# One gathered tile in 95 moved from GpSimd's queue to single row loads of SyncE, with a loop step of 24 batches in place of 8

## The edit

A step has 24 batches, and every ring and slot grows with it: 24 batches of rows, 12 batches of indices and features a slot, 6 pairs of keys. In every step but the first, tile 3 of batch 10 is left out of GpSimd's gathers. SyncE loads 16 source nodes at a time into registers from DRAM and issues one DMA per row, with the row's address from a register: 80 rows in the second half of the step before, 48 rows at the start of the step itself. ScalarE and VectorE wait for the four semaphores of these rows ahead of batch 10. SyncE loads the next indices once ScalarE has scaled the rows (`scaled`), where it waited for the gathers to land.

```diff
-UNROLL = 8
+UNROLL = 24
 LOAD = UNROLL // 2
+SYNC_U = 10
+EARLY = 80
+LOT = 16
...
+        def is_fetched(i, u):
+            return u == SYNC_U and (not isinstance(i, int) or i > 0)
...
         def landed(i, u, n):
+            if u == SYNC_U:
+                return 48 * i + 64
...
         def by_dma(i, u, last):
-            return tiles(u, last) - is_picked(i, u, last)
+            return tiles(u, last) - is_picked(i, u, last) - is_fetched(i, u)
...
+            def fetch(i, some):
+                for at in range(some.start, some.stop, LOT):
+                    sp.load(node_regs, sync_src[0:1, bass.ds(i * P + at, LOT)])
+                    if at == 0:
+                        sp.wait_ge(prods_done, UNROLL * (i - 1) + SYNC_U + 1)
+                    for k in range(LOT):
+                        node = sp.snap(node_regs[k], min_val=0, max_val=n_nodes - 1)
+                        sp.dma_start(rows[at + k:at + k + 1, SYNC_U, PICK_T, :],
+                                     x_rows[bass.ds(node, 1), :]).then_inc(fetched[(at + k) // NEAR], 16)
...
             def step(i, first, more):
                 free_edges(UNROLL * i)
                 load_edges(2 * i + 1, 1)
...
-                load_nodes_of(PAIRS * i + 4, 1)
-                for u in (3, 1, 0, 2):
-                    sp.wait_ge(gathered[u], landed(i, u, TILES))
+                load_nodes_of(PAIRS * i + PAIRS // 2 + 2, 1)
+                if not first:
+                    fetch(i, range(EARLY, P))
+                sp.wait_ge(scaled, UNROLL * i + LOAD)
                 load_src(2 * i + 2, 0)
                 free_edges(UNROLL * i + LOAD)
                 load_edges(2 * i + 2, 0)
...
                 if more or tail > LOAD:
-                    for u in (7, 5, 6, 4):
-                        sp.wait_ge(gathered[u], landed(i, u, TILES))
+                    fetch(i + 1, range(EARLY))
+                    sp.wait_ge(scaled, UNROLL * (i + 1))
                     load_src(2 * i + 3, 1)
...
             def scale_rows(i, u, last, n=TILES):
+                if is_fetched(i, u):
+                    for q in range(TILES):
+                        act.wait_ge(fetched[q], 16 * NEAR * i)
...
             def messages(i, u, n, last, first_of, between):
+                        if is_fetched(i, v):
+                            for q in range(TILES):
+                                dve.wait_ge(fetched[q], 16 * NEAR * i)
```

More of the change, by code:

```diff
@@ L91, in at_least, with build @@
         eng.wait_ge(sem, value)
-def build(nc, x_rows, x_cols, x_table, src, pick_keys, pick_src, dst, dst_first, first_cols, dst_rows, feat,
+def build(nc, x_rows, x_cols, x_table, src, sync_src, pick_keys, pick_src, dst, dst_first, first_cols, dst_rows, feat,
           sh, w1, b1,
@@ L107, in build @@
     n_steps = quarter // NODE_STEP
-    assert n_iters >= 4 and n_steps >= 4 and tail == 6 and 2 <= last_tiles < 2 * TILES
+    assert n_iters >= 4 and n_steps >= 4 and tail % 2 == 0 and tail > LOAD and 2 <= last_tiles < 2 * TILES
     assert nodes_pad == QUARTERS * n_steps * NODE_STEP >= n_nodes + WINDOW
@@ L112, in build @@
     picks = n_pairs - 1 - FREE
-    assert UNROLL == 8 and pick_src.shape[1] == picks and picks == PAIRS * (n_iters - 1)
+    assert pick_src.shape[1] == picks and 3 <= tail // 2 - 2 < 3 + PAIRS // 2
     assert pick_keys.shape[1] == (PAIRS * n_iters + 1) * P
@@ L165, in build @@
         first_nodes = sb("first_nodes", [P, P], I16)
-        node_slot = [sb(f"node_slot{s}", [P, 2, P], I16) for s in range(2)]
+        node_slot = [sb(f"node_slot{s}", [P, PAIRS // 2, P], I16) for s in range(2)]
         key_row = [sb(f"key_row{s}", [P, P], I16) for s in range(2)]
@@ L219, in build @@
         turn = sem("turn")
+        fetched = [sem(f"fetched{q}") for q in range(TILES)]
         zeroed = sem("zeroed")
@@ L279, in tiles, with picks_in_pair @@
             return (last_tiles + 1 - u % 2) // 2 if is_last_pair(u, last) else TILES
+        def picks_in_pair(w, last):
+            return not last or w <= tail // 2 - 2
         def is_picked(i, u, last):
             return u % 2 == 1 and (not isinstance(i, int) or i > 0 or u // 2 >= FREE) and not is_last_pair(u, last)
+        def is_fetched(i, u):
+            return u == SYNC_U and (not isinstance(i, int) or i > 0)
         def landed(i, u, n):
+            if u == SYNC_U:
+                return 48 * i + 64
             if u % 2 == 0:
@@ L341, in load_nodes_of @@
                 sp.dma_start(node_slot[s][:, :, :].rearrange("p k e -> p (k e)"),
-                             pick_keys[:, bass.ds((k - 1) * P, 2 * P)].broadcast_to([P, 2 * P])
+                             pick_keys[:, bass.ds((k - 1) * P, PAIRS // 2 * P)].broadcast_to([P, PAIRS // 2 * P])
                              ).then_inc(nodes_in[s], 16)
@@ L356, in free_edges @@
                 at_least(sp, msg_ready, n)
+            def fetch(i, some):
[7 more added lines that the diff above has]
+                                     x_rows[bass.ds(node, 1), :]).then_inc(fetched[(at + k) // NEAR], 16)
+            node_regs = [sp.alloc_register(f"node{k}") for k in range(LOT)]
             def step(i, first, more):
@@ L369, in step @@
                 load_edges(2 * i + 2, 0)
-                sp.wait_ge(keys_found, PAIRS * i + 3)
-                load_nodes_of(PAIRS * i + 6, 0)
+                sp.wait_ge(keys_found, PAIRS * i + PAIRS // 2 + 1)
+                load_nodes_of(PAIRS * i + PAIRS + 2, 0)
                 if more or tail > LOAD:
-                    for u in (7, 5, 6, 4):
-                        sp.wait_ge(gathered[u], landed(i, u, TILES))
+                    fetch(i + 1, range(EARLY))
+                    sp.wait_ge(scaled, UNROLL * (i + 1))
                     load_src(2 * i + 3, 1)
@@ L381, in _ @@
             if tail > LOAD:
+                fetch(n_iters - 1, range(EARLY, P))
                 free_edges(UNROLL * (n_iters - 1))
@@ L484, in pick_part @@
                 r, w = PAIRS * i + u // 2, u // 2
-                if u % 2 == 0 and (not first or w > 0) and (not last or w == 0):
+                if u % 2 == 0 and (not first or w > 0) and picks_in_pair(w + 1, last):
                     pick(r, w % 2, range(SOME_LOWS, LOWS))
-                if u % 2 == 1 and not last:
+                if u % 2 == 1 and picks_in_pair(w + 2, last):
                     pick(r + 1, (w + 1) % 2, range(0, SOME_LOWS))
@@ L643, in step @@
                             one_hot(i, u)
-                        if not last and u % 2 == 0:
+                        if u % 2 == 0 and picks_in_pair(u // 2 + 2, last):
                             key_distances(PAIRS * i + u // 2 + 1, (u // 2 + 1) % 2)
-                        if not last and u % 2 == 1:
+                        if u % 2 == 1 and picks_in_pair(u // 2 + 2, last):
                             distant_masks(PAIRS * i + u // 2 + 1, (u // 2 + 1) % 2)
@@ L864, in picks_before @@
                 w = u // 2
-                if u % 2 == 1 and (not first or w > 0) and (not last or w == 0):
+                if u % 2 == 1 and (not first or w > 0) and picks_in_pair(w + 1, last):
                     multiply_pick(PAIRS * i + w)
@@ L869, in picks_after @@
                 w = u // 2
-                if u % 2 == 1 and (not first or w > 0) and (not last or w == 0):
+                if u % 2 == 1 and (not first or w > 0) and picks_in_pair(w + 1, last):
                     sum_pick(i + (u + 2) // UNROLL, PAIRS * i + w, (u + 2) % UNROLL)
[L872 to L876, removed]
+                if u % 2 == 1 and picks_in_pair(w + 3, last):
+                    k, slot, at = PAIRS * i + w + 2, w // (PAIRS // 2), w % (PAIRS // 2)
+                    if at == 0:
+                        dve.wait_ge(nodes_in[slot], 16 * i + 16)
+                    find_keys(node_slot[slot][:, at, :], k, w % 2)
                     compare_keys(k, w % 2)
@@ L1064, in layouts @@
     group_first = dst.reshape(batches // 2, 2, TILES, P)[:, 0, :, 0]
+    sync_src = src.reshape(batches, TILES * P)[SYNC_U::UNROLL, PICK_T * P:]
     highs = -(-n // KEYS)
@@ L1088, in layouts @@
         "src": src.reshape(batches * TILES, P).T,
+        "sync_src": sync_src.reshape(1, -1),
         "pick_keys": pick_keys.reshape(1, -1).view("<i2")[:, ::2],
```

## The computation

```python
h = jax.nn.relu(edge_feat @ W1 + b1)
w = (h @ W2 + b2).reshape(e, 4, MUL, MUL)
s_e, v_e = s[src], v[src]                      # the gather
m0 = ALPHA * (einsum('ei,eio->eo', s_e * sh0, w_000) + C110 * einsum('eim,em,eio->eo', v_e, sh1, w_110))
m1 = ALPHA * (einsum('ei,em,eio->eom', s_e, sh1, w_011) + einsum('eim,eio->eom', v_e * sh0, w_101))
out = segment_sum(concat(m0, m1), dst) + self_term
return layernorm(x + out)
```

## Baseline

| | |
|---|---|
| median of 3 runs | 3470.95 us (3468.35 to 3472.86) |
| the profiled execution, its own time | 3470.98 us |
| its span | 3468.8 us |
| granted TensorE clock | 0.998 |
| TensorE matmul busy | 3170.5 us, 91% |
| VectorE busy | 3229.2 us, 93% |
| ScalarE busy | 2712.5 us, 78% |
| GpSimd busy | 2598.5 us, 75% |
| hardware DMA queue (SyncE's): packets, MB | 118532, 80.49 |
| software DMA queue (GpSimd's): packets, MB | 87584, 45.02 |

### One profiled run, no edit

One profiled execution on the slowest core, in us unless ns is written; L12 is line 12 of the kernel. 1 busy time (PEld: TensorE's weight loads), 2 busy tenths in 40 slices (PEclk: granted clock), 3 DMA queues, 4 the chain that ended last, 5 costly groups with the idle time before them and its releaser, 6 DMA issues.

```text
span 3468.8 us, 97172 instructions
## 1 busy us (share of the span) xinstructions
PE 3170.5 (91%) x24279; PEld 1956.7 (56%) x24279; DVE 3229.2 (93%) x8266; ACT 2712.5 (78%) x9783; POOL 2598.5 (75%) x2741
## 2 busy tenths in 40 slices
PE   6999999999999999999999999999999999999997
PEld 3555555555555555555555555555555555555554
DVE  9999999999999999999999999999999999999997
ACT  6887777777777777777777777777777777777776
POOL 7777777777777777777777777777777777777774
PEclk9999999999999999999999999999999999999999
DMA  4111111111111111111111111111111111111111
GB/s 111 35 34 34 34 34 34 34 34 35 34 34 34 34 32 34 34 34 34 35 34 34 34 34 35 34 34 34 34 35 34 34 34 31 34 34 35 34 34 40
DMA packets 206136, 125.73 MB, mean 36 GB/s; under 512 B 107711, under 2 KB 180228, under 8 KB 205956
## 3 DMA queue, kind: packets, MB, share of 16 engines
q0 software_dynamic: 87584, 45.02, 9.6%
q1 hardware_dynamic: 118532, 80.49, 9.0%
HBM read 123.69 MB, written 1.60 MB: 36 GB/s over the span
## 4 chain that ended last, share of the span: by engine, by line
PE 23%; DVE 21%; POOL 21%; issue 17%; DMA 15%; DVEq 2%; POOLq 1%; SPq 0%; ACT 0%; ACTq 0%
POOL rows L414 21%; DMA rows<-x_rows_dram,src_slot 13%; PE pick_ps L477 9%; DVE prod L807 5%; PE w_ps L447 5%; PE win_ps L460 5%; DVE prod L797 5%; DVE win_sum L898 2%; DVE prod_s L785 2%; DMA src_slot<-src_dram 2%; PE w_ps L441 2%; DVE sum_s L814 2%; PE hid_ps L432 2%; DVE inputs L792 1%; PE pick_ps L496 1%
## 5 line engine op out<-in xcount | busy, mean ns | idle before, releaser
L414 POOL DMA_INDIRECT rows<-x_rows_dram,src_slot x2737 | 2598.3, 949 | 836.9 <-issue 728.8
L593 ACT ACTIVATE inputs<-rows,sh_slot 128x32 f32<-128x32 f32 x3125 | 747.8, 310 | 716.4 <-DMA rows<-x_rows_dram,src_slot 688.5
L477 PE MATMUL pick_ps<-x_high,masks 128*128 128x384 f32 (+1 forms) x3104 | 1143.1, 368 | 0.0
L477 PE MATMUL pick_ps<-x_low,masks 128*128 128x384 f32 (+1 forms) x3104 | 1057.3, 341 | 0.0
L460 PE MATMUL win_ps<-prod,onehot 128*32 128x360 f32 x6250 | 636.0, 477 | 220.2 <-issue 145.1
L447 PE MATMUL w_ps<-w_sb,hidden 64*128 64x256 f32 x6250 | 805.8, 377 | 0.3 <-ACT hidden L581 0.3
L601 ACT ACTIVATE dist<-cst,dst_sb 128x32 f32<-128x32 f32 x3125 | 737.3, 308 | 9.4 <-DVE general L978 9.4
L797 DVE TENSOR_TENSOR prod<-w_ps,inputs 128x768 f32<-128x768 f32 (+1 forms) x782 | 740.6, 947 | 0.0
L477 PEld LDWEIGHTS pick_ps<-x_high,masks 128*128 128x128 f32 x3104 | 582.0, 188 | 280.4 <-issue 277.9
L447 PEld LDWEIGHTS w_ps<-w_sb,hidden 64*128 64x128 f32 x6250 | 604.2, 189 | 61.1 <-ACT hidden L581 0.8
L477 PEld LDWEIGHTS pick_ps<-x_low,masks 128*128 128x128 f32 x3104 | 584.3, 188 | 2.1
(11 more groups left out here) (71 smaller groups left out, 2206.7 us busy)
## 6 DMA issues: line engine op xcount, KB each, us to landing
feat_slot<-feat_dram SPq DMA_DIRECT2D x196, 256.0 KB
rows<-x_rows_dram,src_slot POOLq DMA_INDIRECT x2737
node_slot<-pick_keys_dram SPq DMA_DIRECT2D x195, 64.0 KB
sh_slot<-sh_dram SPq DMA_DIRECT2D x196, 32.0 KB
src_slot<-src_dram SPq DMA_DIRECT2D x196, 8.0 KB
y_sb<-x_table_dram SPq DMA_DIRECT2D x1, 1664.0 KB, 10.5
dst_sb<-dst_dram SPq DMA_DIRECT2D x4, 392.0 KB, 6.6
acc<-x_cols_dram SPq DMA_DIRECT2D x1, 1200.0 KB
```

The source lines that it names most:

```text
L414: pool.indirect_dma_start(out=rows[:, u, t, :], out_offset=None, in_=x_rows, in_offset=bass.IndirectOffsetOnAxis(ap=src_slot[u // LOAD][:, ...
L477: mm = pe.matmul(pick_ps[:, 0:some * ROW], masks[s][:, low, :], table[:, low, 0:some, :].rearrange("p h c -> p (h c)"), start=low == 0 and ...
L593: op = act.activation(inputs[:, u % 2, t, 0:ROW], rows[:, u, t, :], ACT.Copy, scale=sh_slot[u // LOAD][:, u % LOAD, t, 0:1])
```

## Timing with the edit

Change in run time: -1.0%.

The kernel takes 3434.32 us (median of 4 runs, 3433.92 to 3435.43) against 3470.44 us before (4 runs as well, one more than in the table above): 36 us less, a ratio of 0.9899 with a 95% interval of 0.9887 to 0.9911. The profiled execution took 3434.06 us, its span 3432.2 us, at a granted clock of 0.986 (0.998 before).

The account below looks back on a forecast made before the run. GpSimd's gapless gather queue was taken to bound the kernel: 2737 gathers at 1.25 us are 3421 us, with 33 us after the last. Taking off 32 gathers, 40 us, gave 3471 - 40 = 3431 us, range 3424 to 3490.

Parts of the forecast that it names:

- GpSimd paces, and 32 gathers fewer are 40 us: GpSimd's gapless gather queue: one tile fewer in each step but the first, 32 gathers at 1.25 us, 40 us saved.
- The row loads fit on SyncE: SyncE, each step: 128 row loads take 67 us and 8 register loads 22 us, 89 of 104 us.
- the 2.7 us: SyncE's register load from DRAM: estimated at 2.7 us at most, 8 a step making 22 us.
- The price of 0.7 us a row or more: SyncE's register-addressed rows: a step takes 112 us, 7 over before, ending at about 3695 us; chance of slower 0.24.
- The longer step saves nothing by itself: Loop of 24 batches and deeper ring of rows: no saving of their own, since GpSimd shows no gap.
- VectorE can win back 40 us of its waits: VectorE: must recover 40 of its 158 us idle ahead of the product on gathered rows, if rows come sooner.
- the 158 us: VectorE's idle time ahead of the product on gathered rows, taken as about all it could win back.

## Review

### Why the prediction was right

**GpSimd paces, and 32 gathers fewer are 40 us: shown, the size a little less.** The forecast took the gain from GpSimd's gapless queue at 1.25 us a gather, 3431 us in all; measured were 3434 us, 36 us less than before (ratio 0.9899, 0.9887 to 0.9911). GpSimd's last gather ends 36.4 us earlier, and the 33 us from there to the end of the span are unchanged. When GpSimd gathered all 2737 tiles again while SyncE loaded its rows into a tile nobody reads, the kernel took the time of before (ratio 0.9997, 0.9988 to 1.0007). So the main cause is the 32 gathers taken from GpSimd's queue. The missing 3.6 us are in the gathers' own length, 951 ns on average where it was 949. What lengthens them stays open: they were 953 ns in a run without any row loads and 949 ns in the run with the rows put aside, so the loads are not needed for it.

**The row loads fit on SyncE: right, by two terms that were both off.** The forecast put a row at 0.52 us and a load of 16 registers at 2.7 us at most, 89 us of a step of 104. Measured were 0.42 and some 3.4 us, so the 2.7 us were no upper bound, and 81 us in all. The price of 0.7 us a row or more, feared as the way to a slower end, did not come; ScalarE waited for fetched rows 1.8 us in the whole run.

**The longer step saves nothing by itself: right, but its price was missed.** With the 24-batch step, no row loads, every tile gathered and the features issued one batch later, the kernel took 3476 us against 3479 (ratio 0.999, 0.998 to 1.0). What the forecast did not see is that the longer loop body is loaded anew in each step: instruction queue q14 moved 4.68 MB where it had moved 0.11 (3.18 MB without SyncE's row loads), and VectorE stands still for about 2.5 us each time it goes back to the head of its loop, 81 us in all.

**VectorE can win back 40 us of its waits: it kept up, but not in the way forecast, and with less to spare.** The forecast took them from the 158 us that VectorE was idle ahead of the product on gathered rows. That idle time did fall, to 95 us: 81 are the new waits at the head of the loop and 13 waits for gathered rows. But elsewhere VectorE waits more, above all for TensorE ahead of the sum `acc` (65 us where it was 18), and its idle time as a whole fell by 12 us only, from 240 to 228. The other 25 us came off its busy time, 3229 to 3204 us. Most of that came with the longer step, as busy time was 3210 us also in the run with every tile gathered and the rows put aside; why it is shorter stays open. With a second tile taken from GpSimd in each step (and nobody fetching it) the kernel took 3405 us, ratio 0.9804, where 31 gathers fewer at 1.25 us asked for 3396. Some 7 us of the difference are longer gathers, 953 ns on average where the changed kernel had 951; and the chain that ended last then ran 73% through TensorE and not through GpSimd.

**The forecast held partly by luck of timing.** With the row loads simply taken out and nothing put in their place, the kernel took 3493 us, slower than before (ratio 1.0056), although GpSimd had 32 gathers fewer. SyncE was then free to issue 768 KB of features at the very moment when VectorE went back to the head of its loop; VectorE stood still for 4.6 us a step, and VectorE and TensorE set the time. Issuing those features one batch later, with no other edit, gave 3440 us (ratio 0.9884). In the changed kernel SyncE's row loads delay the features: they are issued 4.6 us on average after VectorE's wait begins, 2.2 us at the least, and that wait lasts some 2.5 us. That the moment of issue decides is shown. How it acts is read from the packets: with the early features the first packet of instructions starts 2.1 to 2.5 us into the wait, and VectorE goes on 2.1 us after its end; with the late features one starts within 0.5 us of the wait's beginning. The forecast weighed the row loads only as a cost, and never the engines' instructions or the moment of the feature load.

### What to carry to other kernels

An engine whose queue has no gap may set the pace even at 75% busy; price a removed instruction by its start-to-start time. A queue without a gap is not enough, though: in the 24-batch kernel without row loads and with every tile gathered, GpSimd's queue had none either, yet the kernel was 23 us slower than before and its span went on for 48 us behind the last gather where it was 33. So look also at the time behind the queue's end and at the chain that ended last, and check that the other engines' spare time covers the gain. A longer loop body has a price of its own: look at the instruction queues and at idle time without a semaphore at the head of the loop, once per step, and keep large loads away from that moment. Taking work off an engine lets what stands behind it start earlier, and that can do harm elsewhere: here it was the feature load.

### What was not expected of the hardware

- A loop of 24 batches loads its instructions anew: 3.18 MB on the instruction queue without the row loads and 4.68 MB with them, against 0.11 MB with 8, and about 2.5 us of VectorE at each return.
- A 768 KB load issued as the loop returns made that 4.6 us, since the packet of instructions came some 2.1 us later. Over 31 steps this cost 59 us: 20 us slower than the kernel before, against 39 us faster with the load one batch later.
- TensorE's granted clock was lower in every kernel with these waits: 0.998 on average before, 0.986 after, 0.980 where VectorE's wait was 4.6 us. In the changed kernel TensorE was busy for 1.10 of the 4 us from 1586 to 1590 us, behind one such wait; from 1590 to 1592 us it was granted 0.50, which is 1.2 GHz, and from 1594 us on 1.00 again. Behind the next one, from 1690.5 to 1692.5 us, it kept 1.00.
- A load of 16 registers from DRAM took SyncE about 3.4 us, the price of eight row loads. The Trainium skill ("Runtime: NRT & Kernel Launch", section "Instruction fetch mechanics") gives about 200 ns a register; as an estimate from that figure 16 of them are 3.2 us, and the 3.4 us of the trace agree.
